# Batch one's gathered expert rows worked on tile by tile, one semaphore per gather, and the second half of its rows turned ahead of the value projection

**Trace summary.** The page is one execution under the profiler, slowest core; times in us unless marked ns, Lnnn a source line. Parts: engine busy times, 40 slices in busy tenths (PEclk is TensorE's granted clock), DMA queues, the critical chain, the costliest instruction groups (busy, mean ns, idle before and its releaser), DMA issues.

```text
span 941.3 us, 25419 instructions
## 1 busy us (share of the span) xinstructions
PE 900.4 (96%) x10209; PEld 662.7 (70%) x10209; DVE 580.4 (62%) x1348; ACT 642.7 (68%) x1094; POOL 307.0 (33%) x393
## 2 busy tenths in 40 slices
PE   8999995599999999999999999999999999999988
PEld 5687684366777777767777777767677776777777
DVE  5557011685666666666666666666666666667795
ACT  3552332487788787887878788787887878787343
POOL 4233802533423223241423223232424232325220
PEclk9998898799999999999999999999999999999999
DMA  8400622100020002002000200110020002000001
GB/s 238 163 2 23 198 99 56 31 2 2 2 94 2 3 6 90 2 2 94 2 3 1 94 3 1 58 38 2 2 94 1 2 2 42 2 2 2 1 12 34
DMA packets 27128, 35.48 MB, mean 38 GB/s; under 512 B 6042, under 2 KB 21716, under 8 KB 26836
## 3 DMA queue, kind: packets, MB, share of 16 engines
q1 hardware_dynamic: 25988, 31.76, 10.2%
q0 software_dynamic: 1024, 2.10, 0.8%
HBM read 28.48 MB, written 5.37 MB: 36 GB/s over the span
## 4 chain that ended last, share of the span: by engine, by line
PE 88%; DVE 5%; issue 2%; ACT 2%; DMA 1%; POOL 1%; SPq 0%; DVEq 0%; ACTq 0%; POOLq 0%
PE CX L444 24%; PE SC L407 19%; PE PT L427 15%; PE MI L388 6%; PE MI L386 3%; PE CX L463 2%; PE SC L1667 2%; PE PT L1678 2%; PE SC L1762 2%; PE SC L1528 1%; PE CX L1776 1%; PE MI L463 1%; PE SC L1444 1%; PE PT L1538 1%; PE MI L1551 1%
## 5 line engine op out<-in xcount | busy, mean ns | idle before, releaser
L566 DVE CUSTOM_DVE_ANT_0 soft<-SC,strips 128x1024 f32<-128x1024 f32 x256 | 303.3, 1222 | 76.8 <-PE SC L407 76.8
L527 ACT ACTIVATE soft<-soft,nmax 128x1024 f32<-128x1024 f32 x256 | 294.2, 1150 | 1.9 <-DVE nmax L566 1.9
L444 PE MATMUL CX<-PTs,V 128*64 128x256 f32 x2048 | 246.2, 383 | 0.0
L512 ACT COPY PTs<-PT 128x1024 f32<-128x1024 f32 x128 | 129.6, 1013 | 134.7 <-PE PT L427 134.7
L407 PE MATMUL SC<-qk 64*128 64x512 f32 x1536 | 209.5, 404 | 3.2 <-DVE nmax L566 1.5
L444 PEld LDWEIGHTS CX<-PTs,V 128*64 128x64 f32 x2048 | 143.3, 137 | 93.3 <-issue 36.1
L427 PEld LDWEIGHTS PT<-ident,soft 64*128 64x128 f32 x4096 | 158.5, 138 | 68.0 <-issue 28.2
L574 DVE COPY PTs<-PT 128x512 f32<-128x512 f32 x128 | 88.6, 692 | 159.8 <-PE PT L427 159.8
L427 PE MATMUL PT<-ident,soft 64*128 64x64 f32 x4096 | 175.6, 225 | 2.7 <-ACT PTs L512 2.4
L407 PEld LDWEIGHTS SC<-qk 64*128 64x128 f32 x1536 | 135.8, 186 | 27.3 <-issue 1.9
L613 POOL TENSOR_TENSOR x<-x,wo_out 128x256 f32<-128x256 f32 x64 | 47.5, 742 | 206.8 <-DVE wo_out L583 206.8
(11 more groups left out here) (281 smaller groups left out, 991.5 us busy)
## 6 DMA issues: line engine op xcount, KB each, us to landing
strips<-bias_vec SPq DMA_DIRECT2D x8, 1920.0 KB, 8.6
arena<-in_L_ffn_w SPq DMA_DIRECT2D x1, 2048.0 KB, 12.3
slots_in<-arena SPq DMA_DIRECT2D x1, 1536.0 KB, 8.6
arena<-slots_in SPq DMA_DIRECT2D x8, 192.0 KB, 3.7
slots_out<-arena SPq DMA_DIRECT2D x8, 192.0 KB, 2.1
x<-in_L_attn_x SPq DMA_DIRECT2D x2, 512.0 KB, 4.3
out<-x SPq DMA_DIRECT2D x4, 256.0 KB, 2.3
arena<-in_L_wmod SPq DMA_DIRECT2D x2, 384.0 KB, 5.3
```

The source lines that it names most:

```text
L444: ins = pe.matmul(CX[hd * DK:(hd + 1) * DK, 0:2 * P], V1[:, vb, t, hd * DK:(hd + 1) * DK], PTs[:, g % 2, hd, t, :], start=(t == 0), stop=( ...
L512: act.copy(turned_out(n, 0), turned_in(0)).then_inc(ev("ptA_out"), 1)
L527: act.activation(soft[:, n % RING, hd, :], soft[:, n % RING, hd, :], ACT.Exp, bias=nmax[:, j:j + 1], scale=-1.0, accum_out=rsum[:, hd, n % ...
L566: dve.tensor_tensor_reduce(soft[:, n % RING, hd, :], SC[hd][:, :], strips[:, u // B % 2, hd, i * P:i * P + S], 1.0, 3.4e38, ALU.add, ALU.m ...
```

**Starting point.**

| | us |
|---|---|
| median of 3 runs (939.58 to 942.33) | 942.2 |
| the profiled execution, its own time | 943.0 |
| span of its trace | 941.3 |
| PE busy | 900.4 (96%) |
| DVE, ACT, POOL busy | 580.4, 642.7, 307.0 |

**Task.**

```
# end of layer 0: capacity-limited top-1 experts
h = gelu(buf @ w1 + b1)                 # per expert, up to 384 rows each
eo = h @ w2 + b2
y = eo[chosen_e, pos] * (chosen_p * kept)
x = x + gb * y
# start of layer 1: 16 heads of 64, with a relative position bias
h = layernorm(x) * (1 + ca) + sa
q, k, v = h @ Wq, h @ Wk, h @ Wv
weights = softmax(q @ k.T + position_bias)
x = x + ga * (weights @ v) @ Wo
```

**Patch.** Each gather of batch one gets a semaphore of its own (`gathered_tile0` to `gathered_tile7`); batch two keeps one for each quarter. DVE's work on quarter 0 is cut into tiles: wait for the tile, scale, add, measure, join, and then the next tile. In quarter 1 tile 4 is scaled between the variance of quarter 0 and the wait for its root; tiles 5 and 6 follow the rows of quarter 0; tiles 4 to 6 are added and measured together, and tile 7 by itself. PE drops a wait on `gathered0`, and turns quarter 1 ahead of chunk 2 (values); ACT puts `norm_out` of quarter 1 ahead of the copy of chunk 2.

```
--- before.py
+++ after.py
@@ -219,6 +219,10 @@
 
             return ap.unsqueeze(1).to_broadcast([ap.shape[0], n, ap.shape[1]])
 
+        def gathered_sem(t):
+
+            return "gathered_tile%d" % t if t < TB else "gathered%d" % (t // 4)
+
         def reversed_block(k):
 
             return 2 * (k // 2) + 1 - k % 2
@@ -790,7 +794,7 @@
 
                 for t in range(b * TB, b * TB + TB):
                     pool.indirect_dma_start(tmp1[:, t, :], None, slots_out,
-                                            bass.IndirectOffsetOnAxis(ap=slot_g[:, t:t + 1], axis=0)).then_inc(ev("gathered%d" % (t // 4)), 16)
+                                            bass.IndirectOffsetOnAxis(ap=slot_g[:, t:t + 1], axis=0)).then_inc(ev(gathered_sem(t)), 16)
 
             gather(0)
             pool.wait_ge(ev("h_ready"), 10)
@@ -960,10 +964,10 @@
                 if k == 0:
                     norm_out(2, (0,), (0,))
             act.activation(rsum[:, 1, 7:8], ident[:, 0:1], ACT.Exp)
-            for c in range(3):
+            for c in range(2):
                 act_chunk(act, 0, c)
             norm_out(2, (0,), (1,))
-            for c in range(3, 6):
+            for c in range(2, 6):
                 act_chunk(act, 0, c)
             act_exp(act, 0, 0)
             act_exp(act, 0, 1)
@@ -1291,23 +1295,24 @@
                 dve.wait_ge(ev("expert_full"), e + 1)
                 tt(slot_rows[:, e * CT:(e + 1) * CT, :], PT[e % 2][:, 0:CAP].rearrange("p (t d) -> p t d", d=D),
                    bc_tiles(b2b[:, e, :], CT), ALU.add).then_inc(ev("expert_out"), 1)
-            def gathered(q):
-
-                dve.wait_ge(ev("gathered%d" % q), 16 * 4)
-                for t in range(4 * q, 4 * q + 4):
-                    ins = dve.scalar_tensor_tensor(out=tmp1[:, t, :], in0=tmp1[:, t, :], scalar=st[:, 7, t:t + 1],
-                                                   in1=mod[:, 0, q // 2, 3, :], op0=ALU.mult, op1=ALU.mult)
-                link(ins)
-                link(tt(x[:, quarter(q), :], x[:, quarter(q), :], tmp1[:, quarter(q), :], ALU.add))
-                for t in range(4 * q, 4 * q + 4):
+            def scaled_tile(t):
+
+                dve.wait_ge(ev("gathered_tile%d" % t), 16)
+                return dve.scalar_tensor_tensor(out=tmp1[:, t, :], in0=tmp1[:, t, :], scalar=st[:, 7, t:t + 1],
+                                                in1=mod[:, 0, t // TB, 3, :], op0=ALU.mult, op1=ALU.mult)
+
+            def added_tiles(a, b):
+
+                link(tt(x[:, a:b, :], x[:, a:b, :], tmp1[:, a:b, :], ALU.add))
+                for t in range(a, b):
                     ins = dve.bn_stats(bst[:, t, :], x[:, t, :])
                 link(ins)
-
-            def quarter_variance(q):
-
-                for t in range(4 * q, 4 * q + 4):
+                for t in range(a, b):
                     ins = dve.bn_aggr(mv[:, t, :], bst[:, t, :])
                 link(ins)
+
+            def quarter_variance(q):
+
                 ts(st[:, 2, quarter(q)], mv[:, quarter(q), 1], EPS, None, ALU.add).then_inc(ev("var_quarter"), 1)
                 dve.wait_ge(ev("var_quarter"), q + 1)
 
@@ -1316,10 +1321,17 @@
                 dve.wait_ge(ev("root_quarter"), q + 1)
                 norm_scaled(quarter(q))
 
-            gathered(0)
+            for t in range(4):
+                link(scaled_tile(t))
+                added_tiles(t, t + 1)
             quarter_variance(0)
+            scaled_tile(4)
             quarter_rows(0)
-            gathered(1)
+            scaled_tile(5)
+            link(scaled_tile(6))
+            added_tiles(4, 7)
+            link(scaled_tile(7))
+            added_tiles(7, 8)
             quarter_variance(1)
             quarter_rows(1)
             for c in range(2):
@@ -1679,12 +1691,12 @@
                                      start=(c == 0), stop=(c == FC - 1))
                     ins.then_inc(ev("expert_full"), 1)
             pe.wait_ge(ev("gelu_out"), E * FC)
-            pe.wait_ge(ev("gathered0"), 16 * 4)
             turn_rows(2, 0)
             pe.wait_ge(ev("hT_ready"), 9)
-            for c in range(3):
+            for c in range(2):
                 pe_chunk(pe, 0, c)
             turn_rows(2, 1)
+            pe_chunk(pe, 0, 2)
             pe.wait_ge(ev("hT_ready"), 10)
             pe_chunk(pe, 0, 3)
             pe_chunk(pe, 0, 4)
```

**Effect.** About level: a run takes 0.31% less time than it did.

| | before | after |
|---|---|---|
| median of 7 runs each, us | 942.2 | 939.29 |
| lowest to highest, us | 939.58 to 942.51 | 937.25 to 940.05 |
| the profiled execution, its own time (span) | 943.0 (941.3) | 938.76 (937.0) |

The ratio is 0.9969, with a 95% interval of 0.9959 to 0.9978: 0.31% faster, between 2.1 and 3.9 us. That is on the line of 0.3% that the prediction drew between the same and faster, and 0.6 us under the forecast. Lines up to about L1290 stand four further down than before (L792 is now L796, L388 is L392), the turns are L1490 and the biased reduction is L570.

What follows compares the result with a forecast made beforehand. PE bounds the kernel (96% busy), but before the first scores the chain of waits leaves it for gathers and DVE; chunk 3 starting 1.85 to 2.74 us earlier, middle 2.3, gives 939.9 us by the median, range 938.0 to 942.2.

Steps and rivals of the forecast that it cites:

- Quarter 0 on DVE: DVE from quarter 0's last landing to the end of its variance: 3.39 us becomes 1.43, saving 1.96 us.
- the double wait: Each quarter 0 scaling on DVE waits on two semaphores, its own step and the gather: 0.06 us added, an estimate.
- The shadow of the root: Tile 4's scaling on DVE runs while ACT takes quarter 0's root, costing 0 to 0.05 us.
- POOL beside DVE: Whether DVE's work slows POOL's gather issue: one beside DVE's add took 0.94 us, as with DVE idle; no slowing shown.
- Quarter 1 on DVE: DVE's work on quarter 1 becomes 0.32 us dearer, 3.71 instead of 3.39; its rows are ready 1.64 us earlier.
- The turn ahead of the values: PE turns quarter 1 before chunk 2, idling from 173.60 to 174.00; chunk 3 can start at 176.01, or behind chunk 2.
- The clock: PE's clock rises 5.2 us after chunk 0 (chunk 3 2.74 earlier) or at 177.1 (1.85 earlier); middle 2.3 us.
- more than the sum: Rival, chance 0.13: PE's clock rises during chunk 1, chunk 3 starts near 175.5; gain 2.6 to 3.2 us.
- What is late next: Batch two's rows from POOL: 0.30 us of slack left ahead of DVE's measures; gains over 2.6 us begin to be eaten.
- The sum: Whole kernel: 943.0 less 2.3 gives 940.7 us for the profiled execution, 939.9 on the median's footing.
- Tiles arriving together: Rival, chance 0.05: quarter 0's four tile chains all run behind the last landing; chunk 3 0.8 us slower, 943.0.
- The clock counted anew from the second turn: Low-clock rival, chance 0.20: PE's idle 0.4 us restarts the 5.2 us count, rise at 179.2; gain only 1.2, 941.0.

Runs made afterwards that it cites:

- e2: Kernel before with only the new order of PE and ACT (quarter 1's turn and scaling moved ahead); 939.7 us against 942.44, ratio 0.9974.
- e3: Changed kernel, but DVE waits for all four gathers of quarter 0 before working its first tile; 941.86 us, ratio 1.0003 to the kernel before.
- e7: Kernel before plus 110 calls of identity matmuls on PE ahead of its wait for the gathers; 947.54 us, ratio 1.0064 to the kernel before.
- e8: Changed kernel with tile 4 scaled behind the rows of quarter 0 instead of ahead of them; 938.79 us, ratio 0.9967 to the kernel before.
- e4: Changed kernel with tiles 5 to 7 scaled in a row and tiles 4 to 7 added and measured together; 938.05 us, ratio 0.9958 to the kernel before.
- e1: Kernel before with only the tiles and their semaphores, PE's and ACT's order left as it was; 938.53 us against 942.44, ratio 0.9973.
- e9: Changed kernel plus 55 calls of identity matmuls on PE ahead of the first turn; 938.52 us, ratio 0.9967 to the kernel before.
- e11: Changed kernel with tiles 4 to 7 added together and POOL issuing batch two's gathers straight behind batch one's; 937.45 us, ratio 0.9968 to the kernel before.

**Why the prediction held, and where it did not.**

- **Quarter 0 on DVE: held, but for the landing.** Tile 3's four steps and the variance took 163.77 to 165.20, 1.43 us, the sum itself (to the hundredth by luck: the 0.06 that it holds for the double wait went into operations and gaps a little longer than reckoned). Tile 2's scaling began at 162.19, straight behind tile 1's chain. But the landing of the last gather took 2.90, where the sum has it come as before, 2.60: tile 3's scaling starts 6.87 us from the first gather, and before the first scaling did at 6.50. So the rows came 1.63 us earlier and not 1.96. This is not one trace's scatter. Tile 3's gather took 2.4 to 2.6 us to land in the four traces in which DVE stood idle until all four had landed (before, e2, e3, e7), and 2.7 to 3.1 in the ten in which DVE was at work on tiles 0 to 2 meanwhile. The chain of waits of e3, whose program differs from the changed kernel in DVE's waits alone, has

```profile
161.85 2.41 DMA probsT<-slots_out,arena
```

  against the 2.90 at 160.77 above. What the overlap costs the landing, some 0.4 us by the middle values of the two groups (2.85 and 2.46), is a term that the prediction put at nothing. By what path DVE's work delays the landing stays open.
- **The shadow of the root: held** (e8). **POOL beside DVE: held for the issue, not for the landing**: the issue at 163.27, beside DVE's scaling at 163.77 and its add at 164.15, took 0.95, as the one at 161.24 in the earlier trace rows. The prediction looked at the issue alone; the landing is what came later.
- **Quarter 1 on DVE: held.** From rows to rows 5.78 became 6.12, 0.34 dearer where 0.32 was reckoned; by e4 it is the split of tile 7 that costs this. Its rows came 1.29 us earlier and not 1.64, as quarter 0's term was short.
- **The turn ahead of the values: held.** PE idles 0.33 ahead of it (0.40 predicted), and chunk 3 stands behind chunk 2. It starts 19.32 from the first gather, which is 176.68 on the times of the trace before; 176.0 to 176.9 was forecast.
- **The clock: the step that failed.** The prediction took it that the rise either follows chunk 0 by 5.2 us or stays at 177.1, and laid the forecast between them; the rival had it counted anew from the idle time at 174. In the changed kernel it came at 175.8, 6.0 behind the start of chunk 0, and on the times of the trace before, whose first gather is 0.46 later, at 176.3. Over the runs it does neither: it came 6.0 (e1), 5.0 (e2), 4.0 (e4), 3.2 (e3) and 2.7 us (e8) behind chunk 0, with the same work on PE ahead of it. The middle value was taken for want of a better reason and was near the truth by luck. With e4's 1.85 from quarter 1's rows to chunk 3 the changed kernel would have had chunk 3 at 18.70 (an estimate: 16.85 + 1.85), 2.7 earlier than before, which is the rival "more than the sum".
- **What is late next: held.** POOL's add ended at 187.48 and DVE came at 187.64: 0.16 of slack, 0.30 predicted; e4 went past it and paid.
- **The sum.** 2.3 predicted, 2.11 from the first gather on, 2.9 by the medians. Two misses partly cancel: quarter 1's rows came 1.29 earlier instead of 1.64, and from them to chunk 3 it took 0.79 less (3.26 to 2.47) instead of 0.66. The trace's figure is at the small end of the interval of 2.1 to 3.9; whether the medians hold another 0.8 of the change's making (a clock that rises early more often, for one) or only the scatter ahead of the gathers and in the tail is left open.
- **The rivals.** Tiles arriving together would have cost the gain, as e3 shows, and they don't arrive together: DVE is through with tiles 0 to 2 before tile 3 lands. The clock counted anew from the second turn would have risen 5.2 behind it; in the changed kernel it rose 2.0 behind it (173.80 to 175.8), 0.4 behind it in e4, and ahead of it in e8.

**What to carry to other kernels.**

Cut work into small pieces where it then runs beside transfers that land one by one, and only there: in quarter 0 three of the four dearer chains were hidden, at the price of a landing 0.3 us later, and in quarter 1, whose tiles had landed, splitting one off cost 0.42 us. When a wait is removed, look up what stands ahead of the freed work in the next engine's order: without the turn ahead of the values a third of this gain stayed in PE's queue. And where a kernel's whole time scatters by more than the gain, measure from the last event ahead of the edit to the first one behind it in the same trace, and once more far behind it, to see that the gain is kept.

**What the runs showed of the hardware.**

- The end of a low stretch of the clock scatters. Windows of e8, where chunk 0 began at 170.23, against those of the changed kernel above:

```profile
172.00:173.00 1.00, 1.00 (x6) 0.23 (x2) 0.59 (x4) 0.98 (x2) 0.00 (x0) 0.51 0.00 0
173.00:174.00 1.00, 0.51 (x4) 0.00 (x0) 0.93 (x5) 0.99 (x3) 0.00 (x0) 1.00 0.00 0
```

  From 0.51 to 1.00 at 173.0, 2.7 us behind chunk 0, and 6.0 in the changed kernel. The Trainium skill (TensorE: Matmul & The Clock Gate, What's actually happening) says that the number of slow matmuls of a start differs between runs of one kernel. The traces here agree as far as they can, being of different kernels with the same work on PE in this stretch. From quarter 1's rows to chunk 3 it took 2.47 us in the changed kernel and 1.64 in e8, so that the difference is worth 0.83 us there.
- The clock fell to 0.50 in the midst of chunks 0 and 1 in e9 (170.6 to 174.0), though a filler had kept PE busy for 12.45 us up to 167.25 and PE paused only 1.38 and 0.93 behind it.
- An indirect gather of 128 rows took 2.4 to 3.3 us to land over all traces, with a median of 2.5, and POOL issued one every 1.25 us whether DVE was busy or not; eight more behind them (e11) did not slow the first eight. The fourth landed later when DVE was working on the three tiles ahead of it (2.90 in the changed kernel, 2.41 in e3).
